# Router norms with tile five turned behind tile four, layer 2's weights loaded in layer 1's attention, and split runs of unread products

### Which function is being tuned?

```python
h = h + _L1_attn_ref(_layernorm(h, axis=-1), ...)
h = h + _L1_ffn_ref(_layernorm(h, axis=-1), ...)

def _L1_ffn_ref(x, Wr, W1, W2, W3):
    tokens = x.reshape(-1, D)
    logits = tokens @ Wr
    probs = jax.nn.softmax(logits, axis=-1)
    topw, tope = jax.lax.top_k(probs, TOP_K)
    gate = jnp.sum(jax.nn.one_hot(tope, E, dtype=topw.dtype) * topw[..., None], axis=1)
    a = jnp.einsum('td,edh->teh', tokens, W2)
    b = jnp.einsum('td,edh->teh', tokens, W1)
    y = jnp.einsum('teh,ehd->ted', jax.nn.silu(a) * b, W3)
    out = jnp.einsum('ted,te->td', y, gate)
```

### Which lines change?

It has three parts. In the four router norms that are followed by a router (their `awake` now has two numbers), tile five is turned directly behind tile four, and the two runs of unread products there (three and two) go. The loads of `l2` and `mla` leave the start of layer 1's expert block and are issued in layer 1's attention, behind the load of layer 1's experts. In the expert blocks of layers 0 and 1, one run of 10 (layer 0) or 22 (layer 1) unread products ahead of the first gathered rows becomes three runs of 5, 4, 4 or 8, 3, 3, with a wait for VectorE between them: for its first copy of an expert, and then for the gates (layer 0) or its second copy (layer 1).

```diff
--- before.py
+++ after.py
@@ -351,6 +351,7 @@
 
             n = done["norms"]
             done["norms"] += 1
+            few = len(awake) == 2
             bufs = stat_bufs["norm"]
             _, mv, _, r = bufs
             base = done["powers"]
@@ -418,10 +419,14 @@
                 go_on(1)
                 turn(2)
                 turn(3)
-                stay_awake(pe, awake[2])
-                go_on(2)
-                turn(4)
-                stay_awake(pe, awake[3])
+                if few:
+                    turn(4)
+                    go_on(2)
+                else:
+                    stay_awake(pe, awake[2])
+                    go_on(2)
+                    turn(4)
+                    stay_awake(pe, awake[3])
                 go_on(3)
                 go_on(4)
 
@@ -2249,7 +2254,7 @@
             link(dve.tensor_reduce(rank[:, :, :], above[:, :, :, :], AX.X, ALU.add))
             return rank
 
-        def column_experts(tag, held, w_in, E, top, H, R, gu_by, dn_by, after, ahead=(), bias=None, dense=None, source=None,
+        def column_experts(tag, held, w_in, E, top, H, R, gu_by, dn_by, after, bias=None, dense=None, source=None,
                            diag_in=None, ROWS=4, held_down=None, biases=None, down_b=None):
 
 
@@ -2402,8 +2407,6 @@
                     @block.sync
                     def _(sp):
                         sp.dma_start(x_dram.rearrange("(t p) d -> p t d", p=P), source[:, :, :]).then_inc(s_xd, 16)
-                        for name in ahead:
-                            load(sp, name)
                         if held_down is not None:
                             sp.dma_start(w_all[:, :, GU:], a[w_in][:, :, GU:].rearrange("e p n -> p e n"))\
                                 .then_inc(held_down, 16)
@@ -2531,7 +2534,11 @@
                             count_chosen()
                             stay_awake(pe, 34 if many else 19)
                             list_rows()
-                            stay_awake(pe, 10 if many else 22)
+                            stay_awake(pe, 5 if many else 8)
+                            pe.wait_ge(s_gu[1][0], 1)
+                            stay_awake(pe, 4 if many else 3)
+                            pe.wait_ge(s_gates if many else s_gu[2][0], 1)
+                            stay_awake(pe, 4 if many else 3)
                             turn(0)
                             pe.wait_ge(s_expert, 1)
                         pe.wait_ge(s_all, all_ready)
@@ -3332,7 +3339,7 @@
                 placed = placed_values("l0a", new, st2)
                 mixing = mix_values(st2, v_fm, v_tm)
                 out_l0 = out_parts("l0o", st2, x_fm, "l0_o", row("l0_bo"), xn,
-                                   (h, xn, False, None, logits_of(weight("l0_router")), (8, 3, 3, 2)), STEPPED, 30,
+                                   (h, xn, False, None, logits_of(weight("l0_router")), (8, 3)), STEPPED, 30,
                                    affine=(row("l0_ln_g"), row("l0_ln_b")))
                 project_attend("l0a", "l0", new, placed, x_fm, out_l0, {"q": q_fm, "k": k_fm, "eq": eq_fm, "ek": ek_fm},
                                {"v": "l0_bv", "q": "l0_bq", "k": "l0_bk", "eq": "l0_beq", "ek": "l0_bek"}, row("l0_bv"),
@@ -3349,16 +3356,18 @@
             def bring_l1(sp):
                 by_image(sp, v_img, 1, (s_vimg,), ((0, IMAGES),))
                 sp.dma_start(l1_w[:, :, :], a["l1_experts"].rearrange("e p n -> p e n")).then_inc(s_l1w, 16)
+                load(sp, "l2")
+                load(sp, "mla")
 
             with ExitStack() as st:
                 q_fm, k_fm, ctx_fm = (sb(f"l1_{n}", [P, KT, PADDED], where=st) for n in ("q_fm", "k_fm", "ctx_fm"))
                 v_img, s_vimg = sb("l1_v_img", [P, IMAGES, D], where=st), sem("l1_vimg", st)
                 out_l1 = out_parts("l1o", st, ctx_fm, "l1_o", None, h,
-                                   (h, xn, False, None, logits_of(weight("l1_router")), (6, 3, 3, 2)),
+                                   (h, xn, False, None, logits_of(weight("l1_router")), (6, 3)),
                                    ((7, 0), (7, D), (6, 0), (6, D), (4, 0)))
                 project_wide(v_img, s_vimg, ctx_fm, out_l1, q_fm, k_fm, 1.0 / P, bring_l1)
             column_experts("l1e", (l1_w, s_l1w, 16), "l1_experts", L1_E, 2, L1_HID, 32, ('dve', 'dve', 'sp'), ('dve', 'dve', 'act'), after="l2",
-                           ahead=("l2", "mla"), diag_in=w_sb[:, FIRST_COLS:])
+                           diag_in=w_sb[:, FIRST_COLS:])
 
 
         recycle()
@@ -3384,7 +3393,7 @@
             k_fm, ctx_fm = (sb(f"mla_{n}", [P, KT, PADDED], where=st) for n in ("k_fm", "ctx_fm"))
             placed = placed_values("mlaa", maker(st), st)
             out_mla = out_parts("mlao", st, ctx_fm, "mla_o", None, xn,
-                                (xn, x0n, True, "w_ln2", logits_of(weight("mla_router")), (8, 3, 3, 2)), STEPPED)
+                                (xn, x0n, True, "w_ln2", logits_of(weight("mla_router")), (8, 3)), STEPPED)
             latent_attend("mlaa", ctx_fm, out_mla, lat, q_fm, k_fm, placed)
         column_experts("l2e", (l2_w[:, 1:, :], s_l2w, 16), "l2_experts", L2_E - 1, 2, D, 32, ("dve", "dve", "sp"),
                        ("dve", "dve", "act"), after="l3", bias=row("mla_rb", L2_E - 1),
@@ -3399,7 +3408,7 @@
             k_fm, ctx_fm = (sb(f"l3_{n}", [P, KT, PADDED], where=st) for n in ("k_fm", "ctx_fm"))
             placed = placed_across(st)
             out_l3 = out_parts("l3o", st, ctx_fm, "l3_o", row("l3_bo"), h,
-                               (h, xn, False, None, logits_of(weight("l3_router")), (8, 3, 3, 2)),
+                               (h, xn, False, None, logits_of(weight("l3_router")), (8, 3)),
                                ((4, 0), (4, D), (5, 0), (5, D), (6, 0)))
             project_across(placed, ctx_fm, out_l3, q_fm, k_fm, 0.25, fetch_l3)
         chunked_experts()
```

### What does the profiler show before the change?

How to read it: one execution, slowest core, us unless ns; L and a number is a source line. 1 busy time by engine, 2 the same in 40 slices (tenths; PEclk the granted TensorE clock), 3 DMA queues, 4 the chain that set the end, 5 groups by cost and what they waited for, 6 DMA issues and landing times. The chain is left out here.

```text
span 700.6 us, 18573 instructions
## 1 busy us (share of the span) xinstructions
PE 647.6 (92%) x7085; PEld 479.7 (68%) x7085; DVE 410.4 (59%) x1066; ACT 242.0 (35%) x576; POOL 274.9 (39%) x313
## 2 busy tenths in 40 slices
PE   7999888899999989989998988889999888999998
PEld 5876788644444868964566776676336667899997
DVE  3839767677766256767815866866782584512211
ACT  2036311155666044134522532324563252111110
POOL 2448801435664121143323826511563381253221
PEclk9999999899999999999999999999999999999999
DMA  9603059734453519766631258002463135587303
GB/s 349 285 1 77 5 212 409 226 111 147 163 158 100 162 46 371 294 229 206 212 98 43 41 212 284 7 3 98 151 220 129 47 38 221 188 285 282 141 21 119
DMA packets 53211, 111.97 MB, mean 160 GB/s; under 512 B 20163, under 2 KB 33668, under 8 KB 50180
## 3 DMA queue, kind: packets, MB, share of 16 engines
q1 hardware_dynamic: 42562, 88.23, 36.5%
q0 software_dynamic: 6144, 15.21, 7.1%
q10 hardware_dynamic: 4418, 7.33, 2.9%
HBM read 96.53 MB, written 14.23 MB: 158 GB/s over the span
## 5 line engine op out<-in xcount | busy, mean ns | idle before, releaser
L287 PE MATMUL ps<-const_sb 128*128 128x128 f32 x988 | 124.6, 282 | 5.0 <-DMA const_sb<-in_consts 4.1
L287 PEld LDWEIGHTS ps<-const_sb 128*128 128x128 f32 x988 | 118.2, 196 | 9.6 <-issue 4.4
L315 POOL TENSOR_TENSOR norm_r<-norm_ve,const_sb 128x2 f32<-128x2 f32 (+1 forms) x24 | 17.5, 730 | 98.1 <-DVE norm_ve L308 78.0
L2563 PE MATMUL ps<-l_room,const_sb 128*64 x104 | 50.3, 607 | 1.4 <-ACT const_sb L2651 1.4
L2563 PE MATMUL ps<-l_w,const_sb 128*32 x132 | 48.8, 506 | 2.7 <-ACT const_sb L2654 0.8
L2563 PE MATMUL ps<-w_sb,const_sb 128*64 128x512 f32 x104 | 50.4, 608 | 0.0
L433 ACT ACTIVATE x_fm<-ps 128x256 f32<-128x256 f32 x35 | 12.2, 382 | 94.6 <-PE ps L406 94.6
L2468 POOL DMA_INDIRECT l0e_y_scratch<-row_sb,l0e_rows_u x26 | 27.6, 1060 | 35.2 <-ACT row_sb L2698 34.8
L2583 PEld LDWEIGHTS ps<-const_sb 128*128 128x128 f32 x117 | 12.2, 142 | 35.7 <-issue 19.0
L2679 ACT ACTIVATE row_sb<-ps 128x256 f32<-128x256 f32 (+1 forms) x53 | 21.4, 404 | 35.4 <-PE ps L2583 35.4
L3159 ACT ACTIVATE l_hid<-ps 128x296 f32<-128x296 f32 x32 | 13.3, 417 | 57.6 <-PE ps L3096 57.6
(11 more groups left out here) (574 smaller groups left out, 1612.4 us busy)
## 6 DMA issues: line engine op xcount, KB each, us to landing
l_w<-in_l_experts SPq DMA_DIRECT2D x1, 8704.0 KB, 26.6
l_room<-in_l_experts SPq DMA_DIRECT2D x1, 8192.0 KB, 23.8
expert_w<-in_l_experts SPq DMA_DIRECT2D x4, 2048.0 KB, 9.2
l_more_w<-in_l_experts SPq DMA_DIRECT2D x4, 2048.0 KB, 9.1
l1e_own_gu<-in_l_experts SPq DMA_DIRECT2D x11, 704.0 KB, 4.5
w_sb<-in_l_biases SPq DMA_DIRECT2D x52, 128.0 KB, 2.9
l_w<-in_l_experts SPq DMA_DIRECT2D x1, 6144.0 KB, 21.6
l2e_own_gu<-in_l_experts SPq DMA_DIRECT2D x11, 512.0 KB, 3.6
```

Source lines behind the costliest of these rows:

```text
L287: pe.matmul(ps[:, bank, 0:P], ident, ident, start=True, stop=True)
L315: pool.tensor_tensor(r[:, t0:t1], ve[:, t0:t1], power, ALU.pow).then_inc(s_rstd, 1)
L2563: mm = pe.matmul(to[c * R:(c + 1) * R, :], xg_fm[:, r % 2, k, c * R:(c + 1) * R], own_gu[:, c - 1, r % 2, c0:c0 + wide] if c else whole(wh ...
```

### What were the times without the change?

| what | us |
|---|---|
| median of three runs | 704.26 |
| the profiled execution, its time / its span | 702.37 / 700.6 |
| TensorE busy / VectorE busy in the span | 647.6 / 410.4 |
| granted TensorE clock, mean of the span | 0.992 |
| layer 1's experts (8704 KB), issued at 261.92, time to landing | 26.6 |
| layer 2's two weight loads (1024 KB, 1416 KB), time to landing | 8.3, 11.1 |
| store of the rows to `x_scratch` in layer 1's experts, time to landing | 5.0 |

### What was expected?

The prediction took TensorE to bound the kernel where the norms end, with VectorE's routing setting the pace from there. Its terms, 3.9 + 1.3 + 0.8 = 6.0 us saved, gave 698.3 us, range 695.5 to 702.0.

### What happened to the run time?

The edit cost 1.1% of the run time.

The changed kernel took 711.0 us (median of five runs, 709.36 to 714.42) against 703.13 us for the kernel before on the same chip. The ratio is 1.0111, with a 95% interval of 1.0084 to 1.0138. It is slower by 1.1%, where 0.9% faster was forecast.

What follows compares the result with a forecast made beforehand.

Steps and rivals of the forecast that it cites:

- four router norms: Router norms of layers 0 to 3: last router product earlier, 1.1 us each for three, 0.6 for layer 2's, together 3.9 us.
- layer 1's gather: Layer 1's experts: first gather about 1.3 us sooner, with layer 2's weights loaded earlier and shorter product runs.
- layer 0's clock: Layer 0's experts: later products partly fill the gather wait before a 0.57 clock costing about 1.7 us; 0.8 us counted.
- a pause behind layer 1's experts: Layer 1's attention: layer 2's 2.4 MB of weights fit between the landing of layer 1's experts and the rows' store.
- The rival: Clock falls in four expert stages, 4 x 1.7 us, plus two 0.6 us late turns: about 706.3 us; chance of slower 0.06.

### Why was the prediction wrong?

The forecast was 698.3 us: 3.9 us from four router norms, 1.3 from layer 1's gather, 0.8 from layer 0's clock. Measured were 711.0 us.

**The main cause was not among its terms.** The step that failed first is that the forecast put the shorter code at nothing. The change takes unread products out of TensorE's program, four instructions each, and by layer 2's attentions the code has moved by 60 instructions: two norms with five products fewer each, layer 0's experts with three more, layer 1's with eight fewer, 15 in all. The kernel before with nothing but such a move, made by merging unread products into wider ones of the same number of columns, took 709.25 us, 1.0125 of the kernel before (interval 1.0068 to 1.0183), as much as the whole change lost within the noise (1.0111, interval 1.0084 to 1.0138). Layer 2's two attentions went from 95.5 to 100.9 us, against 100.7 in the changed kernel. With the instructions' number put back by small products the changed kernel took 96.0 us there and 1.0038 in all. A move by 256 instructions, also by wider products and with one fetch of code fewer, left it at 95.3 us.

The mechanism, as far as the traces show it: TensorE's program arrives in 58 fetches of 16 KB, 256 instructions each. In layer 2's first attention the changed kernel's four waits end 256 of TensorE's records apart, each 2.3 to 2.6 us after a fetch started: there the code had run out. The attentions issue very small products (96 of them in 1.1 to 1.3 us), and TensorE stands still up to 1.4 us at a time. Which products the borders of the fetches fall on depends on the number of instructions ahead of them. In layer 2's first attention the changed kernel waited four times for 3.06 us in place of twice for 1.17 us. In the second one three waits (0.49, 1.41 and 0.43 us; 0.72 and 1.04 before) were followed by a stretch at half clock, in which eight matmuls of the output took 3.78 us instead of 1.99. In the kernel with the code moved alone (the kernel before with wider products) a stretch of half clock came at the end of the first attention instead. So the loss is partly the waits, partly the clock behind them, and the split between the two varies. That the waits brought the clock down is not shown: the slow stretch came behind them in both runs, and no run tests it by itself.

The Trainium skill, "Runtime: NRT & Kernel Launch", section "Instruction fetch mechanics", says that an engine's instructions are refilled in 16 KiB blocks of 256 instructions by a DMA queue of its own, and that crossing a border is "mostly hidden". The trace agrees on the block, with 0.95 MB in 58 packets and one packet fewer for 256 instructions fewer. On "mostly hidden" it agrees for the program as a whole, where ten at most of the 58 borders show a wait for "issue" of over 0.25 us. In these attentions it differs, with single waits of 0.4 to 1.4 us; the measurement decides.

**The norms' gain was over-sized, and then taken back.** The forecast had 1.1 us for each of three norms and 0.6 for the fourth. Between the last normalized tile and the next block the changed kernel gained 0.77, 0.77, 0.58 and 0.76 us, 2.9 in place of 3.9. The estimate failed here: with tile five turned at once, three router products in a row, 1.5 us, wait for TensorE itself and no longer for ScalarE's copies. The next failure is that the removed products were counted as pure delay. They also held the clock. Behind layer 1's norm it fell to 0.56, the 12 unread products that open the next block took 4.54 us instead of 2.92, and the count of the chosen, which VectorE waits for, came 1.1 us later in its block. Layer 2 lost 0.7 us in the same way, up to its first own copies. With the norms' old runs put back the clock stayed full and both losses were gone. So some 1.8 of the 2.9 us were lost again in the profiled execution. With the norms alone, and small products in place of the full ones, the clock fell behind all four norms, and the kernel ran at 1.0053, by that ratio 3.7 us slower; 1.6 us of that are the small products' cost and not the change's. What the norms are worth net lies, by these estimates, between a gain of about 1 us and a loss of about 2, so its sign stays open.

**The gather came sooner as forecast, but the changed kernel did not keep the lead.** The gather of layer 1's first rows took 3.4 us instead of 4.8, 1.4 us less where 1.3 was forecast. The loads alone brought the first turn 1.0 us forward, up to the end of the 22 unread products. With the shorter runs as well it was 1.4 us, so both parts were needed, as the forecast said. Its reason was wrong in one step: layer 2's loads were to fit into a pause behind layer 1's experts, but that was 1.8 us long, and the store of the rows took 8.4 us instead of 5.0. This cost the gather nothing, since the store still landed 3.9 us ahead of it; the forecast had not counted on that slack. In the whole time the loads alone show 0.9987 (0.9953 to 1.0022), which doesn't settle a gain of this size. In the changed kernel's profiled execution a wait of 2.3 us for the third rows' copies ate the lead and the clock fell behind it. That wait was 0.5 us in the change with its code put back in place, and 0.5 us with the loads and the shorter runs alone, so the early loads don't explain it; where it came from stays open. In the profiled executions of the loads alone, and of the loads with the shorter runs, layer 1's experts took 71.8 and 71.2 us instead of 72.7, so there the lead was kept.

**Layer 0's 0.8 us did not show.** The forecast allowed the first turn to come up to 0.6 us later; it came 1.2 us later, in an execution in which the products between VectorE's signals ran at half clock. In two other kernels with the split runs it came 0.3 and 0.5 us later. In the changed kernel the clock did rise behind that turn, from 0.57 to 1.00, as the forecast wanted it, but half speed stood ahead of the turn. The expert block as a whole, from the store of the rows to fetching back the products, took 118.8 us against 119.0. The other runs, with and without the split, lie between 117.2 and 119.8 us, so nothing can be told from it.

**The rival named the right family, but not the place.** The forecast's own way to a slower kernel was half clock in four expert stages, 706.3 us. The clock did fall behind norms, but the larger loss came by the code's place, in attentions, whose own instructions the diff doesn't touch.

### What carries over to other kernels?

A change that adds or takes out instructions, unread ones too, moves all the code behind it: where an engine runs dense stretches of very small instructions, look for waits for "issue" there before and after, and test the move alone, by adding or merging instructions that do no harm. Before an edit is called slower for its own reasons, compare it with its code back in place. Products that nobody reads are not free to remove when they are all that holds the clock; look at the granted clock of the stretch behind them, not only at the stretch that they stand in.

### What did the runs show of the hardware that had not been expected?

- TensorE's code comes in fetches of 16 KB, one for 256 instructions: 58 packets and 0.95 MB for the program, 57 and 0.93 MB with 256 instructions fewer. The four waits of the changed kernel in layer 2's first attention ended 2.3 to 2.6 us after the start of the fetch ahead of them, 256 records apart.
- A small product of 32x32 in float32 costs about 0.1 us (three of them 0.30 us from one turn to the next), enough to use up most of a gain of 0.8 us when five stand on the path.
- Ahead of layer 1's block TensorE was counted as busy for 7.89 of 8.30 us, and its clock fell to 0.56 right behind that; the last 1.5 us were router products of eight columns. In the kernel before, with five full unread products in that tail and 7.84 of 8.30 us busy, it stayed at 1.00. A high busy share in the profile did not say that the clock would hold.
